# Second layer of a two-layer model: who makes the bf16 parts, the layer norms and the output bias, and in which order

**Trace summary.** How to read it: one execution, slowest core, us unless ns; L and a number is a source line. 1 busy time by engine, 2 the same in 40 slices (tenths; PEclk the granted TensorE clock), 3 DMA queues, 4 the chain that set the end, 5 groups by cost and what they waited for, 6 DMA issues and landing times. The chain is left out here.

```text
span 1863.2 us, 41541 instructions
## 1 busy us (share of the span) xinstructions
PE 1635.4 (88%) x15606; PEld 1456.5 (78%) x15606; DVE 1264.6 (68%) x3683; ACT 1087.1 (58%) x2727; POOL 517.0 (28%) x1048
## 2 busy tenths in 40 slices
PE   6856754999999999999999999999947988988986
PEld 6745543899999999998999999999936777777764
DVE  4557774666776677677667767766645777777864
ACT  2467764566767766675766667566713444444543
POOL 1547871122223222222222222222210111111100
PEclk9978875999999999999999999999977999999998
DMA  5667783333033213302320331220023343343440
GB/s 153 161 183 219 214 260 119 86 92 92 4 92 93 51 44 92 93 20 75 92 69 27 92 93 37 59 75 3 1 68 103 109 149 107 117 149 115 123 137 18
DMA packets 100543, 180.96 MB, mean 97 GB/s; under 512 B 16109, under 2 KB 78829, under 8 KB 92493
## 3 DMA queue, kind: packets, MB, share of 16 engines
q1 hardware_dynamic: 99910, 176.73, 34.0%
q10 hardware_dynamic: 432, 1.57, 0.2%
HBM read 111.01 MB, written 78.25 MB: 102 GB/s over the span
## 5 line engine op out<-in xcount | busy, mean ns | idle before, releaser
L961 POOL TENSOR_TENSOR ya<-ey,e 128x32 f32<-128x32 f32 x768 | 283.6, 380 | 754.3 <-ACT e L998 749.4
L1218 PE MATMUL ps<-ey 128*128 128x144 f32 x3072 | 414.8, 288 | 3.0 <-DVE ey L1092 2.7
L1218 PEld LDWEIGHTS ps<-ey 128*128 128x128 f32 x3072 | 387.4, 190 | 13.5 <-DVE ey L1092 12.9
L998 ACT ACTIVATE e<-ps 128x288 f32<-128x288 f32 x768 | 296.4, 419 | 145.3 <-PE ps L1218 112.0
L1242 PE MATMUL ps<-gu,e 128*128 128x144 f32 x2560 | 346.5, 289 | 0.4 <-DVE gu L1080 0.4
L1242 PEld LDWEIGHTS ps<-gu,e 128*128 128x128 f32 x2560 | 322.6, 190 | 10.0 <-issue 9.3
L1011 ACT ACTIVATE ey<-ps 128x288 f32<-128x288 f32 x640 | 248.3, 410 | 99.4 <-PE ps L1242 69.3
L1080 DVE SCALAR_TENSOR_TENSOR gu<-ey,e 128x256 f32<-128x256 f32 x640 | 270.0, 422 | 0.0
L1092 DVE SCALAR_TENSOR_TENSOR ey<-ey,ya 128x32 f32<-128x32 f32 x640 | 115.0, 189 | 190.0 <-ACT ey L1011 172.1
L1077 DVE SCALAR_TENSOR_TENSOR gu<-e,ey 128x32 f32<-128x32 f32 x768 | 158.5, 211 | 81.2 <-ACT e L998 77.0
L1529 PE MATMUL ps<-mask,identb 128*128 128x256 bf16 x512 | 144.2, 282 | 42.7 <-DVE nmax L1434 15.3
(11 more groups left out here) (182 smaller groups left out, 3030.9 us busy)
## 6 DMA issues: line engine op xcount, KB each, us to landing
k_scratch<-expo SPq DMA_DIRECT2D x16, 1024.0 KB, 5.5
k2n<-k_scratch SPq DMA_DIRECT2D x16, 1024.0 KB, 11.7
qstk<-tok_parts SPq DMA_DIRECT2D x16, 768.0 KB, 5.5
kstk<-tok_parts SPq DMA_DIRECT2D x16, 768.0 KB, 8.2
tok_parts<-partsb SPq DMA_DIRECT2D x32, 384.0 KB, 2.6
tok_parts<-partsb SPq DMA_DIRECT2D x32, 256.0 KB, 2.9
tok_parts<-tok_parts SPq DMA_DIRECT2D x28, 256.0 KB, 7.0
tok_parts<-partsa SPq DMA_DIRECT2D x18, 384.0 KB, 2.6
```

Of the source, the lines that this page charges most:

```text
L961: pool.tensor_tensor(ya[:, a], ey[:, a, :, P:EW], e2[:, a, :, P:EW], ALU.add).then_inc(ya_done, 1)
L998: act.activation(e2[:, a], prod(a)[:, :, 0:EW], ACT.Copy).then_inc(sq_act, 1)
L1218: last = pe.matmul(prod(a)[:, i, 0:EW], ey[:, a, i, 0:P], ey[:, a, i, :], start=True, stop=True)
```

**Timings so far.**

| What | Value |
| --- | --- |
| time, median of 3 runs (lowest to highest) | 1873.28 us (1867.57 to 1878.34) |
| time of the profiled execution, its span | 1865.05 us, 1863.2 us |
| TensorE, VectorE, ScalarE, GpSimd busy over the span | 88%, 68%, 58%, 28% |
| the same from 1550 to 1600 us, within the second layer | 42.55, 37.82, 22.18, 7.24 us of 50 |
| granted clock of TensorE in that stretch, share of 16 DMA engines | 1.00, 0.42 |
| one subtraction of the parts on VectorE (128x512) | 0.68 us |
| one reduction of maxima on VectorE | 0.95 us |
| the three small instructions for the maxima's parts | 1608.07 to 1608.65 us, 0.6 us |
| one scaling of a layer norm (two instructions) | 0.73 us |

**Reference program.**

```python
h = h + _L0_ffn_ref(_layernorm(h), L0_ffn_weight)                 # "tern": ternary weights
h = h + _L1_attn_ref(_layernorm(h), L1_attn_Wq, ...)              # "attn"
h = h + _L1_ffn_ref(_layernorm(h), w_real, w_imag, bias)          # "four": a Fourier product
...
def _layernorm(x, axis=-1, eps=1e-05):
    m = jnp.mean(x, axis=axis, keepdims=True)
    v = jnp.var(x, axis=axis, keepdims=True)
    return (x - m) / jnp.sqrt(v + eps)
...
    q, k, v = ...                                                 # 16 heads of 16 numbers, with biases
    mask = jnp.triu(jnp.full((s, s), -jnp.inf, dtype=x.dtype), k=1)
    scores = (jnp.einsum('bqhd,bkhd->bhqk', q, k) + mask) * inv_scale
    attn = jax.nn.softmax(scores, axis=-1)
    out = jnp.einsum('bhqk,bkhd->bqhd', attn, v)
```

**Patch.** In the second layer alone:

- VectorE makes only the remainder (the f32 value less the first part) and the third part; ScalarE casts the remainder to the middle part in between.
- The statistics of the layer norms "four" and "tern" are taken together, with maxima of a pair of heads between the statistics and their aggregation where a small copy stood before. The three layer norms get statistics, means and roots of their own.
- The addition of the output bias goes from VectorE to GpSimd.
- On VectorE the maxima's first parts come right after the maxima of pair 4, the third part of k after them and after the "tern" scaling; the maxima of pairs 6 and 7 come ahead of the "attn" statistics and aggregation, and the maxima's second parts ahead of the "attn" scaling.
- On TensorE the "attn" transposes go from before the transposed logits of pair 1 to just before the plain logits of pair 1, and on ScalarE the copy that follows them goes back behind two other pieces.

The products with the mask stay as they were.

```diff
@@ -1345,6 +1349,24 @@
 
                 @block.gpsimd
                 def _(pool):
+                    def root(kind, c):
+
+                        if has(c):
+                            q, n = turn[kind, c], KINDS.index(kind)
+                            pool.wait_ge(ln_stat, q * NT + NT)
+                            pool.tensor_tensor(rstd3[:, n], mv3[:, n, :, 1], half[:, 2:4], ALU.add).then_inc(pow_step, 1)
+                            pool.wait_ge(pow_step, q + 1)
+                            pool.tensor_tensor(rstd3[:, n], rstd3[:, n], half[:, 0:2], ALU.pow).then_inc(ln_rstd_done, 1)
+
+                    def output_bias(c):
+
+                        if has(c):
+                            pool.wait_ge(h_done, c + 1)
+                            if has(c - 1):
+                                pool.wait_ge(stored, c * 16)
+                            pool.tensor_tensor(res[:], h[:, c * NT:(c + 1) * NT, :],
+                                               bf[:].unsqueeze(1).to_broadcast([P, NT, D]), ALU.add).then_inc(bias_done, 1)
                                                    ALU.add).then_inc(va_done, 1)
-                        for r in (("four", b - 1), ("tern", b + 3), ("attn", b + 3)):
-                            if has(r[1]):
-                                ln_rstd(pool, turn[r], ln_stat, pow_step, ln_rstd_done)
+                        root("four", b - 1)
+                        root("tern", b + 3)
+                        output_bias(b - 1)
...
 
+                    def second_part(c, a):
+
+                        if has(c):
+                            act.wait_ge(rest_done, 2 * c + a + 1)
+                            act.activation(parts[:, a, 1], rest[:, a], ACT.Copy).then_inc(second_done, 1)
+
                     for b in STEPS:
                         c = b + 2
                         exponentials(b, 0)
                         copy_xT(b - 1, 3)
-                        copy_yT("attn", c)
                         exponentials(b, 1)
...
@@ -1399,12 +1428,14 @@
                         if has(c):
                             act.wait_ge(k_ps, c + 1)
                             copy_qk(act, 1, q32, parts, k_done, (1,), (0, 1))
+                        second_part(c, 0)
                         exponentials(b, 3)
                         if has(c):
                             act.wait_ge(v_ps, c + 1)
                             if has(c - 1):
                                 act.wait_ge(va_done, c * NT)
                             act.activation(vst[:].rearrange("p t d -> p (t d)"), bank(2), ACT.Copy).then_inc(v_done, 1)
+                        second_part(c, 1)
                         copy_yT("four", b - 1)
                         exponentials(b, 4)
...
 
+                    def carried(c, u):
+
+                        if has(c):
+                            maxima(c, u)
+                        else:
+                            n = (1, 2, 6, 7).index(u)
+                            dve.tensor_copy(passed[:, n:n + 1], half[:, n:n + 1])
+
                     def statistics(kind, c):
 
                         if has(c):
-                            dve.tensor_copy(passed[:], half[:])
-                            ln_statistics(dve, c, turn[kind, c], ln_step, ln_stat)
+                            for i in range(NT):
+                                dve.bn_stats(stats3[:, KINDS.index(kind), i, :], h[:, c * NT + i, :]).then_inc(ln_step, 1)
+
+                    def aggregate(kind, c):
+
+                        if has(c):
+                            n = KINDS.index(kind)
+                            for i in range(NT):
+                                dve.bn_aggr(mv3[:, n, i, :], stats3[:, n, i, :]).then_inc(ln_stat, 1)
 
                     def scale(kind, c):
 
                         if has(c):
-                            if turn[kind, c] > 0:
-                                dve.wait_ge(yT_ps, turn[kind, c])
-                            ln_scale(dve, c, turn[kind, c], ln_rstd_done, y_done)
-
-                    def split(c, a, copied, done):
+                            q, n = turn[kind, c], KINDS.index(kind)
+                            if q > 0:
+                                dve.wait_ge(yT_ps, q)
+                            dve.wait_ge(ln_rstd_done, q + 1)
+                            for i in range(NT):
+                                dve.tensor_scalar(y[:, i, :], h[:, c * NT + i, :], mv3[:, n, i, 0:1], rstd3[:, n, i:i + 1],
+                                                  ALU.subtract, ALU.mult).then_inc(y_done, 1)
+
+                    def remainder(c, a, copied):
 
                         if has(c):
                             dve.wait_ge(copied, c * 2 + 2)
-                            dve.tensor_tensor(parts[:, a, 1], q32[:, a], parts[:, a, 0], ALU.subtract).then_inc(split_step, 1)
-                            dve.tensor_tensor(rest[:, a], q32[:, a], parts[:, a, 0], ALU.subtract).then_inc(split_step, 1)
-                            dve.wait_ge(split_step, c * 4 + 2 * a + 2)
+                            if has(c - 1):
+                                dve.wait_ge((q_parts, k_parts)[a], c)
+                            dve.tensor_tensor(rest[:, a], q32[:, a], parts[:, a, 0], ALU.subtract).then_inc(rest_done, 1)
+
+                    def third_part(c, a, done):
+
+                        if has(c):
+                            dve.wait_ge(second_done, 2 * c + a + 1)
                             dve.tensor_tensor(parts[:, a, 2], rest[:, a], parts[:, a, 1], ALU.subtract).then_inc(done, 1)
 
...
                     for b in STEPS:
+                        c = b + 2
+                        both = [r for r in (("four", b - 1), ("tern", b + 3)) if has(r[1])]
                         maxima(b + 1, 0)
                         if has(b - 1):
                             attention_out(dve, b - 1, 1, xo_ps, out_step, h_done)
-                        maxima(b + 1, 1)
-                        if has(b - 1):
                             dve.wait_ge(h_done, b)
-                            statistics("four", b - 1)
-                        maxima(b + 1, 2)
+                        carried(b + 1, 1)
+                        for r in both:
+                            statistics(*r)
+                        if both:
+                            dve.wait_ge(ln_step, (turn[both[-1]] + 1) * NT)
+                        carried(b + 1, 2)
+                        for r in both:
+                            aggregate(*r)
+                        remainder(c, 0, q_done)
+                        maxima(b + 1, 3)
                         scale("four", b - 1)
-                        statistics("tern", b + 3)
-                        maxima(b + 1, 3)
-                        split(b + 2, 0, q_done, q_parts)
+                        third_part(c, 0, q_parts)
+                        remainder(c, 1, k_done)
+                        maxima(b + 1, 4)
+                        maxima_parts(b + 1, 0)
                         scale("tern", b + 3)
+                        third_part(c, 1, k_parts)
                         if b == STEPS[0]:
                             clear_tiles()
-                        maxima(b + 1, 4)
-                        split(b + 2, 1, k_done, k_parts)
-                        maxima_parts(b + 1, 0)
-                        if has(b - 1):
-
-                            if has(b - 2):
-                                dve.wait_ge(stored, (b - 1) * 16)
-                            dve.tensor_tensor(res[:], h[:, (b - 1) * NT:b * NT, :],
-                                              bf[:].unsqueeze(1).to_broadcast([P, NT, D]), ALU.add).then_inc(bias_done, 1)
                         maxima(b + 1, 5)
                         if has(b - 1):
                             dve.wait_ge(bias_done, b)
@@ -1507,11 +1563,14 @@
                             dve.tensor_tensor(h[:, rows, :], h[:, rows, :], bank(2).rearrange("p (t d) -> p t d", t=NT),
                                               ALU.add).then_inc(ffn_done, 1)
                             dve.wait_ge(ffn_done, b + 4)
-                            statistics("attn", b + 3)
-                        maxima(b + 1, 6)
+                        carried(b + 1, 6)
+                        statistics("attn", b + 3)
+                        if has(b + 3):
+                            dve.wait_ge(ln_step, (turn["attn", b + 3] + 1) * NT)
+                        carried(b + 1, 7)
+                        aggregate("attn", b + 3)
+                        maxima_parts(b + 1, 1)
                         scale("attn", b + 3)
-                        maxima(b + 1, 7)
-                        maxima_parts(b + 1, 1)
...
@@ -1586,8 +1645,6 @@
                         transposed_logits(b, 0)
                         weighted_values(b - 1, 3)
                         logits(b + 1, 0)
-                        if has(c):
-                            features("attn", c)
                         transposed_logits(b, 1)
```

(19 more changed lines are left out.)

**Effect.** Slower: a run takes 1.8% more time than it did.

The changed kernel takes 1905.78 us (1899.31 to 1910.63, 4 runs) against 1872.58 us of the kernel before in the same session: a ratio of 1.0185, 95% interval 1.0151 to 1.0218. It is slower by 33.2 us. The profiled execution has a span of 1904.5 us against 1863.2 us.

The account below looks back on a forecast made before the run. A second path of the same length, through k's store and reload (10.25 us), was taken to bound the second layer's step. +0.2 and -0.4 us a step gave 16 x -0.2 = -3 us: 1870 us, range 1850 to 1884.

Parts of the forecast that it names:

- the bias on GpSimd lies beside the path: Second layer: adding the output bias on GpSimd was taken to be off the path setting the step, with no cost given.
- the saved waits would gather ahead of the reload: Second layer: most of TensorE's 2.6 us of waits a step would reappear before the reload, as k's path isn't shortened.
- The slack of 0.4 us a step in the reload: Second layer, reload after k's third parts: slack in some steps was put at -0.4 us a step.
- The new small costs on TensorE: TensorE's packed stretch before k's third parts end: moved q transposes and later "four" scaling, +0.2 us a step.
- The hand-over of the parts between VectorE and ScalarE: Second layer: passing parts in order might delay copies and exponentials 0.7 us a step, giving 1884 us; slower overall 0.22.

**Why the prediction was wrong.**

**The step that failed** is the sentence that the bias on GpSimd lies beside the path. It was placed by its engine and its length, not by what VectorE does at that moment. The bias started 0.16 us before VectorE's scaling of the layer norm ahead of the Fourier product, and that scaling took 1.58 us in place of 0.73 us. The new order had put this scaling behind the maxima of pair 3, where TensorE wants its result at once, and TensorE waited for it in each step, 0.86 us in the one shown and 10.5 us from 1450 to 1800 us. This is the main cause of the measured slowdown of 33.2 us: with the bias alone put back on VectorE the kernel took 1888.77 us, 15.1 us above the kernel before, and with the bias left on GpSimd but held until the scaling was over, 12.9 us above. Half and more of the loss hangs on that meeting in the kernel as it stood. What the meeting is worth depends on what else delays a step: 11.8 us between two kernels whose TensorE was kept busy with added products, and 8 to 12 us (in excess over the kernel before, and in time) between two with 64 tiny products at TensorE's start. The Trainium skill, SBUF — State Buffer, § *SBUF: two separate sides*, says that a pair of ports which VectorE and GpSimd share goes as an exclusive lock to a GpSimd operation or to a VectorE operation of certain kinds (in a two-port mode, or with two inputs in SBUF), and that whichever starts first holds it for the whole instruction. The traces agree: with GpSimd first the scaling went from 0.73 to 1.58 us, with VectorE's subtractions first the bias went from 1.27 to 2.20 us. Which of these kinds the scaling is, no run shows. Elsewhere such a meeting cost nothing: the scaling of the attention's layer norm took 1.48 us beside another addition on GpSimd, and TensorE did not wait for it.

**That the saved waits would gather ahead of the reload** was right. TensorE's wait for the maxima's parts went, its waits for the reload rose from 4.1 to 22.0 us, and with the bias back on VectorE the steps with neither a late landing nor a low clock nor a slow reload took 27.25 to 27.45 us, as before the change. From the maxima of the fourth pair on, the chain of such a step runs through the store and reload of q and k, and the new order hardly shortened that: 12.58 us in place of 13.14 us, 0.44 us of it in the reload itself.

**That a gathered wait costs no more than a scattered one** was assumed without being said, and failed. Before the change TensorE waited 0.8 to 1.1 us at three places and its granted clock stayed at 1.00. Its longest wait for the reload, 1.7 us, left the clock there too. After it, eight of nine such waits of 1.92 to 3.23 us were followed by a clock of 0.50 to 0.60 over the next 4 us, and one, of 2.41 us, was not. With the bias on VectorE and three products of no use put into that wait (1.56 us of it), the clock stayed at 1.00 and the kernel took 1873.60 us, the time before, though it did more; but of the late writes told of below it also had one in place of six. The Trainium skill, TensorE: Matmul & The Clock Gate, § *HAM oscillation — how this bites in real kernels*, tells of products that start at the lower clock again after each wait for data; the stretch at 0.50 behind the wait of 2.69 us agrees, the wait of 2.41 us with the clock at 1.00 behind it does not.

**The slack of 0.4 us a step in the reload** went the other way in the sum. In one undisturbed step the reload did take 5.21 us in place of 5.65 us. But the 8 KB write of the maxima ahead of the reload landed in 3.8 to 4.2 us in five steps where 2.3 us is usual, and such steps took 29.4 to 32.8 us, up to 4.5 us above the 28.3 us of that undisturbed step. A packet of instructions lay inside each of those landings. Shifting the packets by half their spacing, with 64 tiny products at the start, moved the long landings elsewhere and brought the changed kernel from 1905.78 to 1891.13 us, 17.1 us above the kernel before. The gains of this and of the bias overlap: 16 us for the shift alone, 18 us for the bias alone, 24 us for both.

**The new small costs on TensorE** (0.2 us a step) were mis-sized. TensorE's half of the step grew by 1.4 us; 1.03 us of it lies between the start of the v projection and the transposes behind the late scaling, 2.81 us in place of 1.78 us.

**The hand-over of the parts between VectorE and ScalarE**, named as the way to slower, isn't the cause: it is still there in the steps of 27.3 us with the bias moved.

**What stays open.** How the part of the loss that the bias doesn't explain, 13 to 15 us, splits between the late landings and the low clock is read from steps alone, as the three products changed both. The steps of the kernel with the bias back on VectorE put it at about equal parts: one with a late landing alone took 28.9 us, one with a low clock alone 28.9 us, those with both 30.3 to 30.9 us, against 27.4 us with neither. The wait that a late landing makes is also what the low clock of the next step followed, so the two are not independent. Two steps were long by a reload of 6.0 and 6.6 us, and why isn't known. Why an instruction packet makes a small write land late isn't shown either, only that one lay inside each of the 41 landings of such writes of 3.7 us and over in all the traces; several others lay inside landings of 2.3 us and did no harm. In the kernel before, eight tiny products at the start, 16 instructions, cost 6.9 us, barely clear of noise, and went with three late landings in place of one.

**What to carry to other kernels.**

Before you move work to an idle engine, look up in the timeline what its neighbour does at that moment, and how soon another engine wants the neighbour's result: a helper's 1.3 us can cost a critical 0.85 us per step. When two paths of a step have the same length, taking waits from one only gathers them in front of the other, and one long wait of TensorE can cost its clock where three short ones did not. When changes of code alone move late steps by microseconds, look for instruction packets among the transfers before you blame the order.

**What the runs showed of the hardware.**

- The program's own loading can meet a transfer on the critical path: in five late steps of the changed kernel an instruction packet (16 KB, from 2.02 MB in 123 packets) inside the landing of an 8 KB write went with 3.8 to 4.2 us in place of 2.3 us. TensorE's program brings two such packets a step (some 510 instructions at about 254 a packet, an estimate from 31,212 instructions and 123 packets), so they nearly keep their place from step to step: 1.8 to 2.2 us after the issue of the write in these five.
- VectorE's f32 subtractions with two inputs kept 0.69 us beside GpSimd's addition that started after them; GpSimd's 1.27 us became 2.20 us.
- Work added to TensorE can make a kernel faster: with three products a step the clock was 1.00, late landings were one in place of six, and the time 1873.60 us against 1888.77 us.
